# Six of sixteen step products on GpSimd, their decay and dt in PSUM, the skip term on TensorE, a shorter routing chain

### Which function is being tuned?

```python
# scan layer, for each of 2 layers
A = -exp(A_log)                                   # (D, N), N = 16
Bm, Cm = h_in @ W_B + b_B, h_in @ W_C + b_C        # (B, L, N)
dt = softplus(h_in @ W_dt + b_dt)                  # (B, L, D)
a = exp(dt[..., None] * A)
u = (dt * h_in)[..., None] * Bm[:, :, None, :]
h[t] = a[t] * h[t-1] + u[t]                        # scan over L
y = einsum('bln,bldn->bld', Cm, h) + D_skip * h_in
y = gelu(y) @ W_mix + b_mix
h_in = h_in + layer_norm(y)
# routing, capacity cap per expert
probs = softmax(x @ Wr + br);  top_p, top_i = top_k(probs, 2)
top_w = top_p / (sum(top_p) + 1e-9)
pos = how many earlier (token, k) pairs chose the same expert
keep = pos < cap;  slot = expert * cap + pos
w = where(keep, top_w, 0), divided by its sum over k + 1e-9
```

### What was edited?

In states 3, 5, 7, 9, 11 and 13 of each phase GpSimd makes step x B, from a row of B that a DMA spreads over the partitions; ScalarE then writes that state's decay to PSUM, and the product goes to the ring in SBUF where the decay was. The rows of B and C share the sixteen slots that held C alone, in the order of their use. The relu part of dt stays in PSUM, dt is summed there and the step is made from it; ScalarE copies dt to SBUF. The skip term is a product with a diagonal matrix that opens the sum of y on TensorE, and GpSimd's addition is gone. The loops over states are written out. In the routing the count per tile is scanned ahead of the TensorE product, the positions come out of PSUM whole, the normalisation of the probabilities is put into the weights, and the weights are made after the row numbers.

```diff
...
+        POOLED = range(3, NS - 2, 2)
+        def by_pool(u):
+            return u % NS in POOLED
+        def pooled_before(u):
+            return u // NS * len(POOLED) + sum(n < u % NS for n in POOLED)
...
+        B_AHEAD = GU
+        ROWS_USED = []
+        for u in range(-B_AHEAD, NS * NPH):
+            if u + B_AHEAD < NS * NPH and by_pool(u + B_AHEAD):
+                ROWS_USED.append((u + B_AHEAD, 0))
+            if u >= 0:
+                ROWS_USED.append((u, 1))
+        ROW_AT = {row: i for i, row in enumerate(ROWS_USED)}
...
+                for i, (u, is_c) in enumerate(ROWS_USED):
+                    if u // NS != p:
+                        continue
+                    if i >= NS:
+                        wait_row_used(sp, ROWS_USED[i - NS])
+                    sp.dma_start(row_slot(u, is_c).rearrange("p (h l) -> p h l", h=NSPLIT),
+                                 bc_dram[p, is_c, :, u % NS:u % NS + 1, :].rearrange("h n l -> n h l")
+                                 .broadcast_to([P, NSPLIT, HALF])).then_inc(row_in[i % NS], 16)
...
-            def add_skip(p):
-                pool.wait_ge(skip_ready, p + 1)
-                pool.wait_ge(g_ready, H_RING + NS * p + SKIP_UNIT + 1)
-                slot_ = g_ring[:, SKIP_UNIT % GU, :]
-                v.tensor_tensor(slot_, slot_, bc[:, :], ALU.add).then_inc(skip_added, 1)
...
+            def step_times_b(u):
+                if u >= 0:
+                    pool.wait_ge(dt_ready, u // NS + 1)
+                    wait_row(pool, u, 0)
+                    pool.wait_ge(scanned, A_RING + u - GU + 1)
+                    v.tensor_tensor(a_ring[:, u % GU, :], du[:, u // NS % 2, :], row_slot(u, 0), ALU.mult)\
+                        .then_inc(pooled, 1)
+            def h_times_c(u):
+                wait_row(pool, u, 1)
+                pool.wait_ge(scanned, A_RING + u + 1)
+                pool.wait_ge(y_added, u + 1)
+                v.tensor_tensor(g_ring[:, u % GU, :], h_ring[:, u % GU, :], row_slot(u, 1), ALU.mult)\
+                    .then_inc(g_ready, 1)
...
-            for p in range(NPH):
-                def product(n):
-                    u = NS * p + n
...
-                    pool.wait_ge(y_added, u + 1)
-                    v.tensor_tensor(g_ring[:, n % GU, :], h_ring[:, n % GU, :], big[:, n, :], ALU.mult)\
-                        .then_inc(g_ready, 1)
...
-                for n in range(NS):
-                    product(n)
-                    if n == SKIP_UNIT + 1:
-                        add_skip(p)
+            for u in range(-B_AHEAD, NS * NPH):
+                if u + B_AHEAD < NS * NPH and by_pool(u + B_AHEAD):
+                    step_times_b(u + B_AHEAD)
+                if u >= 0:
+                    h_times_c(u)
...
-                v.activation(work[:, 1, :], dt_banks(p), ACT.Relu, bias=cols[:, 0, l:l + 1]).then_inc(relu_done, 1)
+                own.need(own.count)
+                v.activation(dt_banks(p), dt_banks(p), ACT.Relu, bias=cols[:, 0, l:l + 1]).then_inc(relu_done, 1)
...
-            def skip(p):
-                act.wait_ge(c_stored, 16 * (p + 1))
-                act.wait_ge(split_ready, 2 * (p + 1))
-                v.activation(bc[:, :], h_in(p), ACT.Copy, scale=cols[:, 1, p // NSEQ:p // NSEQ + 1])\
-                    .then_inc(skip_ready, 1)
+            def copy_dt(p):
+                act.wait_ge(dt_ready, p + 1)
+                v.activation(dt[:, p % 2, :], dt_banks(p), ACT.Copy).then_inc(dt_copied, 1)
...
+                    if by_pool(u):
+                        act.wait_ge(scanned, A_RING + u - 1)
+                        v.activation(bank(2 * (n % 2), 2), step, ACT.Exp, scale=scale).then_inc(a_ready, 1)
+                    else:
...
-                        nn = n + r
-                        v.activation(a_ring[:, i + r, :], dt[:, p % 2, :], ACT.Exp,
-                                     scale=negA[:, p // NSEQ, bass.ds(nn, 1)]).then_inc(a_ready, 1)
...
+                        v.activation(a_ring[:, n % GU, :], step, ACT.Exp, scale=scale).then_inc(a_ready, 1)
...
+                copy_dt(p)
+                act.wait_ge(dt_copied, p + 1)
...
+            for l in range(NL):
+                last = v.tensor_scalar(skip_w[:, l, :], ident[:, :], cols[:, 1, l:l + 1], None, ALU.mult)
+            last.then_inc(skip_w_ready, 1)
...
-                v.tensor_tensor(rest[:, 0:HALF], bc[0:96, 0:HALF], split[p % 2][:, 0:HALF], ALU.subtract)\
-                    .then_inc(split_first, 1)
+                v.scalar_tensor_tensor(rest[:, 0:HALF], bc_banks(p)[0:96, :], bbc[0:96, p // NSEQ:p // NSEQ + 1],
+                                       split[p % 2][:, 0:HALF], ALU.add, ALU.subtract).then_inc(split_first, 1)
...
-                own.link(v.tensor_reduce(total, p_, AX.X, ALU.add))
-                own.link(v.reciprocal(inverse, total))
-                own.link(v.tensor_tensor(p_, p_, bc_t(inverse), ALU.mult))
...
-                v.tensor_tensor(routed[:, js, :], ohk[0][:, js, :], ohk[1][:, js, :], ALU.add).then_inc(counted, 1)
...
-                own.link(v.tensor_copy(z2[:, js, D + 1], i8f[:, js, 0]))
-                own.link(v.tensor_tensor(pair_sum, m8[:, js, 0], m8[:, js, 1], ALU.add))
-                own.link(v.tensor_scalar(pair_sum, pair_sum, 1e-9, None, ALU.add))
+                by_expert = lambda x: x.rearrange("p j e -> p e j")
+                own.link(v.tensor_tensor(routed[:, :, js], by_expert(ohk[:, 0, js, :]), by_expert(ohk[:, 1, js, :]),
+                                         ALU.add))
+                v.tensor_tensor_scan(cum[:, :, :].rearrange("p e j -> p (e j)"),
+                                     not_first[:, :, :].rearrange("p e j -> p (e j)"),
+                                     routed[:, :, :].rearrange("p e j -> p (e j)"), 0.0, ALU.mult, ALU.add)\
+                    .then_inc(counted, 1)
...
+                wait_z2_free(dve)
+                own.mark(v.tensor_copy(z2[:, js, D + 1], i8f[:, 0, js]))
+                own.link(v.tensor_reduce(total, p_, AX.X, ALU.add))
+                own.mark(v.tensor_tensor(pair_sum, m8[:, js, 0], m8[:, js, 1], ALU.add))
...
+                dve.wait_ge(pos_ready, r + 1)
+                pos = count_bank[:, 0:n_tiles * NE].rearrange("p (e j) -> p j e", e=NE)
+                for k in range(TOPK):
+                    own.mark(v.tensor_tensor(own_pos[:, k, js, :], ohk[:, k, js, :], pos, ALU.mult))
+                own.need(own.count)
+                own.link(v.tensor_reduce(posk[:, :, js], own_pos[:, :, js, :], AX.X, ALU.add))
+                own.mark(v.scalar_tensor_tensor(slotk[:, :, js], i8f[:, :, js], float(CAP), posk[:, :, js],
+                                                ALU.mult, ALU.add))
+                own.mark(v.tensor_scalar(keep[:, :, js], posk[:, :, js], float(CAP), None, ALU.is_lt))
+                own.link(v.tensor_scalar(posk[:, :, js], posk[:, :, js], float(CAP), float(2 * ROWS),
+                                         ALU.is_ge, ALU.mult))
+                v.tensor_tensor(into[:, :, js], slotk[:, :, js], posk[:, :, js], ALU.add).then_inc(idx_made, 1)
...
-                dve.wait_ge(pos_ready, r + 1)
-                own.link(v.tensor_copy(cnt[:, :, js], count_bank[:, NT * NE:(NT + n_tiles) * NE]
-                                       .rearrange("p (j e) -> p e j", e=NE)))
-                own.link(v.tensor_tensor_scan(cum[:, :, :].rearrange("p e j -> p (e j)"),
-                                              not_first[:, :, :].rearrange("p e j -> p (e j)"),
-                                              cnt[:, :, :].rearrange("p e j -> p (e j)"), 0.0, ALU.mult, ALU.add))
-                own.link(v.tensor_tensor(cum[:, :, js], cum[:, :, js], cnt[:, :, js], ALU.subtract))
-                own.link(v.tensor_tensor(pos[:, js, :], by_tile(count_bank[:, 0:n_tiles * NE]),
-                                         cum[:, :, js].rearrange("p e j -> p j e"), ALU.add))
-                own.link(v.tensor_tensor(slot[:, js, :], pos[:, js, :], bc_e(iota_cap), ALU.add))
-                for i, (k, src, dst_) in enumerate((k, src, dst_) for k in range(TOPK)
-                                                   for src, dst_ in ((pos, posk), (slot, slotk))):
-                    own.mark(v.tensor_tensor(tmp4[i][:, 0:n_tiles, :], ohk[k][:, js, :], src[:, js, :], ALU.mult))
+                    own.mark(v.tensor_tensor(wk[:, k, js], m8[:, js, k], top, ALU.mult))
...
-                for i, (k, dst_) in enumerate((k, dst_) for k in range(TOPK) for dst_ in (posk, slotk)):
-                    own.mark(v.tensor_reduce(dst_[:, k, js], tmp4[i][:, 0:n_tiles, :], AX.X, ALU.add))
-                own.need(own.count)
-                own.link(v.tensor_scalar(keep[:, :, js], posk[:, :, js], float(CAP), None, ALU.is_lt))
-                own.link(v.tensor_scalar(posk[:, :, js], keep[:, :, js], -float(2 * ROWS), float(2 * ROWS),
-                                         ALU.mult, ALU.add))
```

(180 more changed lines are left out.)

6 lines of the change are left out of this document (removed).

### Where does the old version spend its time?

How to read it: one execution, slowest core, us unless ns; L and a number is a source line. 1 busy time by engine, 2 the same in 40 slices (tenths; PEclk the granted TensorE clock), 3 DMA queues, 4 the chain that set the end, 5 groups by cost and what they waited for, 6 DMA issues and landing times.

```text
span 490.6 us, 4301 instructions
## 1 busy us (share of the span) xinstructions
PE 318.4 (65%) x1152; PEld 169.5 (35%) x1152; DVE 353.3 (72%) x623; ACT 185.2 (38%) x240; POOL 280.1 (57%) x192
## 2 busy tenths in 40 slices
PE   0398642888579684796847966595400599999900
PEld 0164310333123231232313323242300478877700
DVE  6568669989989999999999997959680022222125
ACT  1025575318319273392733940025110133233201
POOL 6769405867558665686656864332777033554432
PEclk9999775889879999999998998799555699999975
DMA  4404489105920059300594000002110233343035
GB/s 96 98 11 188 202 254 387 49 0 203 387 101 0 0 177 388 127 0 1 160 390 141 0 0 0 3 8 94 50 46 30 57 95 115 102 133 101 16 104 158
DMA packets 37817, 54.81 MB, mean 112 GB/s; under 512 B 7282, under 2 KB 17067, under 8 KB 37542
## 3 DMA queue, kind: packets, MB, share of 16 engines
q1 hardware_dynamic: 34982, 50.03, 30.1%
q0 software_dynamic: 2816, 4.57, 3.2%
HBM read 45.00 MB, written 10.82 MB: 114 GB/s over the span
## 4 chain that ended last, share of the span: by engine, by line
DVE 36%; PE 25%; issue 17%; ACT 9%; DMA 6%; POOL 3%; SPq 1%; DVEq 1%; ACTq 0%; POOLq 0%; PEldq 0%
PE ps L1028 24%; DVE h_ring L946 17%; DVE ps L939 4%; ACT a_ring L632 4%; POOL x_rows L471 2%; DMA big<-in_W 2%; DVE du L924 1%; DVE tok L772 1%; DMA a_ring<-y_tok 1%; DVE h_ring L1015 1%; DVE hT L828 1%; POOL big L414 1%; ACT L589 1%; DVE ps L822 1%; DVE stats L755 1%
## 5 line engine op out<-in xcount | busy, mean ns | idle before, releaser
L454 POOL TENSOR_TENSOR g_ring<-h_ring,big 128x1024 f32<-128x1024 f32 x64 | 155.5, 2433 | 109.8 <-DVE h_ring L946 80.8
L946 DVE TENSOR_TENSOR_SCAN h_ring<-a_ring,ps 128x1024 f32 (+1 forms) x64 | 143.6, 2271 | 5.7 <-issue 5.6
L1028 PE MATMUL ps<-g_ring,ident 128*128 128x512 f32 x256 | 131.8, 642 | 0.8 <-POOL g_ring L454 0.8
L1028 PE MATMUL ps<-split,sel 96*128 96x512 bf16 (+1 forms) x160 | 53.4, 404 | 74.8 <-DVE h_ring L946 71.4
L632 ACT ACTIVATE a_ring<-dt,negA 128x1024 f32<-128x1024 f32 (+1 forms) x64 | 70.8, 1142 | 66.8 <-DVE h_ring L946 42.8
L939 DVE TENSOR_TENSOR ps<-du,ps 128x1024 f32<-128x1024 f32 x64 | 75.5, 1214 | 5.9 <-PE ps L1028 5.6
L1028 PE MATMUL ps<-big 128*128 128x128 f32 (+1 forms) x448 | 75.5, 326 | 2.8 <-ACT big L668 1.0
L1028 PEld LDWEIGHTS ps<-g_ring,ident 128*128 128x128 f32 x256 | 52.5, 206 | 51.2 <-issue 42.6
L483 POOL DMA_INDIRECT y_tok<-big,dest_i x40 | 38.8, 971 | 52.5 <-DVE big L998 41.9
L1028 PEld LDWEIGHTS ps<-big 128*128 128x128 f32 x448 | 59.7, 194 | 16.0 <-issue 5.6
L1028 PEld LDWEIGHTS ps<-split,sel 96*128 96x128 bf16 x160 | 11.5, 101 | 132.2 <-DVE h_ring L946 112.7
(11 more groups left out here) (164 smaller groups left out, 333.4 us busy)
## 6 DMA issues: line engine op xcount, KB each, us to landing
big<-c_dram SPq DMA_DIRECT2D x64, 512.0 KB, 9.9
big<-in_W SPq DMA_DIRECT2D x16, 256.0 KB, 3.1
x_rows<-big SPq DMA_DIRECT2D x1, 2600.0 KB, 9.5
big<-x_rows SPq DMA_DIRECT2D x8, 325.0 KB, 3.2
y_tok<-big SPq DMA_DIRECT2D x1, 2048.0 KB, 14.0
a_ring<-y_tok SPq DMA_DIRECT2D x8, 256.0 KB, 5.0
out<-h_ring SPq DMA_DIRECT2D x4, 256.0 KB, 2.5
y_tok<-big,dest_i POOLq DMA_INDIRECT x40
```

What stands on the lines that cost most here:

```text
L454: v.tensor_tensor(g_ring[:, n % GU, :], h_ring[:, n % GU, :], big[:, n, :], ALU.mult)\
L946: v.tensor_tensor_scan(h_ring[:, i + r, :], a_ring[:, i + r, :], bank(2 * r, 2), 0.0, ALU.mult, ALU.add).then_inc(scanned, 1)
L1028: return v.matmul(out_ap, lhsT, rhs, start=start, stop=stop)
```

### How long did it take before?

| what | value |
|---|---|
| median of 3 runs | 493.33 us (493.27 to 494.33) |
| profiled execution | 492.37 us, span 490.6 us |
| mean granted TensorE clock | 0.873 |
| TensorE matmul busy | 318.4 us (65%) |
| VectorE busy | 353.3 us (72%) |
| ScalarE busy | 185.2 us (38%) |
| GpSimd busy | 280.1 us (57%) |
| DMA moved | 54.81 MB, mean 112 GB/s |

### Faster or slower?

Run time went down by 4.0%.

The kernel after takes 473.78 us (median of 4 runs, 473.37 to 474.78) against 493.83 us before; the ratio is 0.9596, with an interval from 0.9573 to 0.9619. It is 20 us faster where 31 us were forecast, inside the range of 454 to 474 us, 0.2 us from its upper end.

A forecast was written before the change was run, and what follows sets the result against it. The prediction took VectorE to bound the loop over states. Three phases give 22 us, the last 7, the routing 3, less 1 for a later start: 31 us off, so 462 us, range 454 to 474.

The forecast's parts named there:

- the three phases with a preparation: Loop over states, its phases before the last: each 7.4 us shorter than 62.90 us, together a gain of 22 us.
- VectorE is the bound of the loop: Loop over states, inner phase: VectorE busy 61.48 of 62.90 us, while GpSimd works 41.61 us.
- The moved products save 7.3 us a phase on VectorE: Loop over states: six of sixteen products leave VectorE in each phase, 6 x 1.21 = 7.3 us.
- The step product falls from 3.2 to 1.2 us with dt in PSUM: Step product on VectorE: 3248 ns between two SBUF tiles, about 1.2 us reading dt from PSUM, 2.0 us less.
- VectorE needs 52.2 us in a phase: Inner phase: VectorE's work after the moved products and cheaper step product, about 61.5 - 9.3 = 52.2 us.
- The two engines come out level, at 55.5 us a phase: Inner phase: VectorE's 52.2 us against GpSimd's 22 products of 2.44 us, 53.7 us; with mutual waits 55.5 us.
- The feared waits in the rings: Loop over states: VectorE and GpSimd wait for each other through rings of four, putting a phase at 55.5 us.
- The base: Loop over states: 62.90 us taken as the length of a phase, from which 55.5 us saves 7.4.
- The last phase gives 7 us and keeps its stall: Last phase, 68.80 us: gains about 7 us and keeps its 5.6 us stall ahead of a scan.
- The routing gives 3 us: Routing: about half of 4.6 us from summed one-hots to row numbers goes, with three small operations before: 3 us.
- The named way to the slower side, GpSimd's products slowing by a third: Loop: GpSimd's products slow to about 3.2 us, phases 70 us, kernel about 513 us; chance of slower 0.04.

### Why was the prediction right in its direction and 12 us too fast?

**What set the outcome.** The forecast was 462 us, in a range from 454 to 474. The kernel became faster, from 493.8 to 473.8 us, because VectorE bounds the loop over states and 24 of its 64 step products went to GpSimd. With no product moved and all else as changed the kernel took 486.2 us. It did not become faster by the forecast 31 us, because a VectorE operation that the change leaves alone, the 32x512 subtraction for the third part of B, grew from 0.68 us to 7.84, 4.53 and 4.54 us. Both its operands lie in SBUF, and it waited until GpSimd, which the moved products keep busy in long rows, rested. With one operand taken from PSUM it took 0.69 us and the kernel 456.4 us: the wait cost 15 us in its three phases and 15.6 to 17.4 us in the whole kernel (15.6 by the ratios to before, 17.4 by the times; the kernel before took 492.1 us in the runs with 456.4).

That the result still lay in the range is in part luck. Without the wait the kernel gains 35.7 us (492.1 to 456.4), 4.7 more than forecast, mainly because the three phases with a preparation then give 25.4 us and not 22. Two misses of opposite sign met.

**VectorE is the bound of the loop: right.** Before, it was busy 59.3 to 61.6 us in the first three phases, of 60.7 to 63.0 us. Its small operation waited 7.16, 3.85 and 3.85 us, and with one operand in PSUM, without these waits, the three phases were 7.3, 3.9 and 3.9 us shorter. With no product moved, three step products that cost 2.0 us less each gave the loop 4.9 us and not 6.1; VectorE's waits for TensorE over the loop came to 6.9 us there, against 5.6 before.

**The moved products save 7.3 us a phase on VectorE: right.** Against the kernel with the operand in PSUM, where the small operation does not wait, they gave 29.8 us (486.2 to 456.4), and 24 x 1.21 us are 29 us. The new form of the scan, with the decay in PSUM, takes 2274 ns, as the old.

**The step product falls from 3.2 to 1.2 us with dt in PSUM: right**, 1224 ns in every phase.

**VectorE needs 52.2 us in a phase: this is the step that failed.** The forecast took the products off VectorE's time and put its waits for a busier GpSimd at nothing; measured were 57.2 us, and 53.3 us with the operand in PSUM. The sign was there: the forecast read the 3248 ns of the step product rightly as dear and did not ask why. It was a wait for GpSimd too. Before, the product starts at 127.12 us while GpSimd works until 129.28 us, and ends at 130.4 us. From the timelines of GpSimd and VectorE before:

```profile
126.10 3.18 POOL L454 TENSOR_TENSOR g_ring<-h_ring,big 128x1024 f32<-128x1024 f32 x1 [2.13 <-DVE h_ring L946]
127.12 3.25 DVE L924 TENSOR_TENSOR du<-dt,hT 128x1024 f32<-128x1024 f32 x1
```

The same question put to the other VectorE operations would have found the subtraction: two operands in SBUF, 0.68 us so far only because GpSimd rested as it came.

**The two engines come out level, at 55.5 us a phase: nearly right but for the wait.** Without the wait an inner phase takes 54.5 us, and the first 50.9 us. With it they take 58.2 to 58.4 us. The feared waits in the rings did not come: over the loop VectorE waited 3.6 us for TensorE and ScalarE together, apart from the stall ahead of the last scan, and not once for a product of GpSimd's. GpSimd was busy 51 us in an inner phase, as one product took 2.35 us and not 2.44.

**The base was mis-sized.** The forecast took 62.9 us as the length of a phase, the width of its windows on the trace. Cut from first scan to first scan the three phases took 60.65, 63.01 and 61.57 us, 61.7 in the mean, so 3.5 us of the 22 that they should give were never there. They gave 10.3 us, and give 25.4 us where the small operation does not wait, above all as the first of them falls to 50.9 us.

**The last phase gives 7 us and keeps its stall: nearly right.** It gave 5.8 us, and the stall ahead of the last scan grew from 5.6 to 6.9 us.

**The routing gives 3 us: right at the place, 2 us at the end.** The row numbers come 3.2 us earlier behind the last scan and the experts' first TensorE work 3.5 us, but from there to the end the kernel took 107.7 us instead of 106.3. What took these 1.4 us was not isolated.

**The named way to the slower side, GpSimd's products slowing by a third, did not come.** They took 2349 and 2351 ns in the mean against 2433 before, where some were held up by VectorE (2.80 and 3.18 us). It was not GpSimd that paid but the VectorE operation that waited for it.

The Trainium skill, page SBUF — State Buffer, section "Who interferes with whom", says that a VectorE instruction with two SBUF inputs contends with a GpSimd instruction that reads SBUF. The traces agree: 0.69 us with one operand in PSUM, 4.5 to 7.8 us with two in SBUF. The section "Summary: rules for kernel authors" of that page of the Trainium skill adds that the second to issue fully blocks until the first finishes. That rule of the Trainium skill speaks of one instruction's length, about 2.35 us for a product here; the measured wait lasted over what was left of a whole row of them.

### What carries over to other kernels?

Before work goes to GpSimd, list the VectorE operations that read two SBUF operands and run in the same stretch: each may wait until GpSimd next rests, and here a GpSimd with a backlog did not rest until it had worked it off. One operand in PSUM takes such an operation out of the contest, and so in part does a place in the order where GpSimd waits for VectorE (464.0 us against 473.8 by that alone). An operation that takes far longer than its like in the profile, here 3.2 against 1.2 us, is a wait to be understood before the sum is made, as others may share its cause.

### What did the runs show of the hardware?

A VectorE operation with two SBUF operands was not let in between GpSimd products that followed each other without any gap on record. It came 111.39 us into the run, in the first of four products that ended at 118.68 us, and ended at 119.23 us; put behind another state it came at 117.44 us into a row of six that ended at 122.09 us, and ended at 122.63 us. In the first case the row ended because GpSimd had no scanned state left: its next product started at 121.69 us, behind VectorE's next scan (119.27 to 121.56 us). The row of products lost nothing by it: four took 9.28 us, 2.32 us each, which is less than the 2.35 us of one, as each starts just before the last one ends.

A gap of about 0.04 us was enough to be let in. In the kernel before, the operation that takes the first bf16 part off the copy of B and C (96x512, two SBUF operands) came at 113.10 us; the running product ended at 113.49 us and the next began at 113.53 us. The operation ended at 114.04 us, 0.94 us long where it took 0.69 us beside an idle GpSimd, and it was the next product that waited: 2.73 us. Why there was a gap in the one kernel and none in the other was not tested. GpSimd and VectorE, timelines of the kernel before:

```profile
111.14 2.36 POOL L454 TENSOR_TENSOR g_ring<-h_ring,big 128x1024 f32<-128x1024 f32 x1 [1.53 <-DVE h_ring L946]
113.10 0.94 DVE L811 TENSOR_TENSOR rest<-bc,split 96x512 f32<-96x512 f32 x1
113.53 2.73 POOL L454 TENSOR_TENSOR g_ring<-h_ring,big 128x1024 f32<-128x1024 f32 x1
```

The other way round the product waits: of two that start 0.1 us apart, with VectorE first (the subtraction put behind another state), the product took 2.80 us instead of 2.35. The old kernel shows the same at the sum of dt, which had two SBUF operands. GpSimd, timeline of the kernel before:

```profile
118.64 2.80 POOL L454 TENSOR_TENSOR g_ring<-h_ring,big 128x1024 f32<-128x1024 f32 x1 [2.37 <-DVE h_ring L946]
121.61 2.36 POOL L454 TENSOR_TENSOR g_ring<-h_ring,big 128x1024 f32<-128x1024 f32 x1 [0.17 <-DVE h_ring L946]
126.10 3.18 POOL L454 TENSOR_TENSOR g_ring<-h_ring,big 128x1024 f32<-128x1024 f32 x1 [2.13 <-DVE h_ring L946]
```

The first product meets the subtraction (0.68 us, from 118.53 us), the third the sum of dt (1.2 us, from 125.89 us); the one between meets neither.
